# 16-head cross attentions with the exponentials turned in 103-row tiles over (head, key) and the values in 32-column tiles

**Profiler page.** How to read it: one execution, slowest core, us unless ns; L and a number is a source line. 1 busy time by engine, 2 the same in 40 slices (tenths; PEclk the granted TensorE clock), 3 DMA queues, 4 the chain that set the end, 5 groups by cost and what they waited for, 6 DMA issues and landing times. The chain is left out here.

```text
span 1880.1 us, 21585 instructions
## 1 busy us (share of the span) xinstructions
PE 1590.3 (85%) x7245; PEld 989.7 (53%) x7245; DVE 1209.1 (64%) x2558; ACT 915.9 (49%) x1633; POOL 429.5 (23%) x362
## 2 busy tenths in 40 slices
PE   4887699996999999978946996979798988699787
PEld 2443477773444444457823554867575755244443
DVE  5664699996566666637464454747686867666344
ACT  2665377783444444422322563436565655266422
POOL 3221233320000000003211221324342433322110
PEclk8899799999999999998775898979899989799879
DMA  6000101002232222200013000010000000300000
GB/s 205 18 1 1 68 35 45 34 1 68 64 72 67 68 68 68 67 4 1 1 45 67 1 1 7 1 45 35 22 34 23 23 1 1 67 1 1 1 1 11
DMA packets 28562, 63.13 MB, mean 34 GB/s; under 512 B 6667, under 2 KB 9125, under 8 KB 27941
## 3 DMA queue, kind: packets, MB, share of 16 engines
q1 hardware_dynamic: 28021, 60.59, 11.6%
q10 hardware_dynamic: 432, 1.18, 0.3%
HBM read 26.62 MB, written 0.52 MB: 14 GB/s over the span
## 5 line engine op out<-in xcount | busy, mean ns | idle before, releaser
L1154 DVE TENSOR_REDUCE neg_max<-bank 128x1 f32<-128x512 f32 (+3 forms) x384 | 216.6, 617 | 156.5 <-PE bank L1057 91.6
L1218 ACT ACTIVATE probs<-bank 128x512 f32<-128x512 f32 (+3 forms) x384 | 193.1, 544 | 130.3 <-PE bank L1088 77.6
L1732 PE MATMUL bank<-operands,KS 128*128 128x512 f32 x768 | 224.3, 401 | 12.8 <-DVE operands L1772 12.7
L1772 DVE TENSOR_TENSOR operands<-att_feat,operands 128x512 fp32r<-128x512 f32 x256 | 224.1, 875 | 0.5
L1782 DVE TENSOR_TENSOR att_feat<-att_feat,bank 128x512 f32<-128x512 f32 x256 | 175.2, 684 | 48.4 <-ACT att_feat L1756 38.7
L1715 PE MATMUL bank<-QM,KS 128*128 128x512 f32 x512 | 205.3, 405 | 0.0
L1057 PE MATMUL bank<-KS,QM 96*128 96x512 f32 (+3 forms) x384 | 167.2, 486 | 43.7 <-ACT KS L1208 36.6
L1040 POOL TENSOR_SCALAR KS<-att_feat,consts 96x512 fp32r<-96x512 f32 x72 | 111.4, 1563 | 307.3 <-PE bank L1088 153.8
L1088 PE MATMUL bank<-QM,KS 128*128 128x512 f32 (+3 forms) x384 | 153.2, 432 | 24.3 <-ACT QM L1199 22.1
L1732 PEld LDWEIGHTS bank<-operands,KS 128*128 128x128 f32 x768 | 140.4, 188 | 57.8 <-DVE operands L1772 29.1
L1744 ACT CAST operands<-att_feat 128x512 fp32r<-128x512 f32 x256 | 157.0, 613 | 9.7 <-DVE att_feat L1782 9.5
(11 more groups left out here) (300 smaller groups left out, 2774.2 us busy)
## 6 DMA issues: line engine op xcount, KB each, us to landing
probs<-in_experts SPq DMA_DIRECT2D x32, 512.0 KB, 3.1
KS<-operands SPq DMA_DIRECT2D x96, 128.0 KB, 2.4
att_feat<-operands SPq DMA_DIRECT2D x63, 128.0 KB, 3.0
sel<-operands SPq DMA_DIRECT2D x48, 128.0 KB, 2.4
QM<-operands SPq DMA_DIRECT2D x24, 128.0 KB, 2.4
gate_parts<-operands SPq DMA_DIRECT2D x24, 128.0 KB, 2.4
weights<-in_weights SPq DMA_DIRECT2D x1, 2560.0 KB, 16.4
weights<-in_weights SPq DMA_DIRECT2D x1, 1992.0 KB, 7.5
```

The costliest lines, as they stand in the source:

```text
L1154: ins = dve.tensor_reduce(o, bank[:, MX_BANKS[n % NX], 0:keys], X_AXIS, ALU.max, negate=True)
L1218: act.activation(probs[:, kt % 2, j, lo:S], bank[:, ST_BANKS[m % NS], lo:S], ACT.Exp, scale=scale).then_inc(*exp_done.up())
L1732: ins = pe.matmul(bank[:, 6 + hf, :], weight_part(n, w)[:, fs], h_part[:, m % 4, x, :].bitcast(F32R), start=False, stop=(n == first + expe ...
L1772: dve.tensor_tensor(h_part[:, i % 4, 1, :].bitcast(F32R), h_buf[:, i % 3, :], h_part[:, i % 4, 0, :], ALU.subtract).then_inc(*lo_ok.up())
```

**Old kernel.**

| | before |
|---|---|
| time, median of 3 runs | 1880.43 us (1877.49 to 1883.99) |
| profiled execution: time / span | 1881.86 us / 1880.1 us |
| mean granted TensorE clock | 0.905 |
| busy: PE, DVE, ACT, POOL | 1590.3, 1209.1, 915.9, 429.5 us |
| DVE L1447, mask multiply, one | 799 ns |
| DVE L1453, maxima, one | 783 ns |
| DVE L1454, subtraction, one | 1347 ns, 0.80 us where POOL is idle beside it |
| POOL L1483, fill, one | 1383 ns |
| ACT L1394, exponential, one | 717 ns |
| ACT L1403, copy of four turned heads, one | 574 ns |

**Computes.**

```python
q = (queries @ Wq.T).reshape(N, Qlen, HEADS, HEAD_DIM)
k = (keys @ Wk.T).reshape(N, Klen, HEADS, HEAD_DIM)
v = (values @ Wv.T).reshape(N, Klen, HEADS, HEAD_DIM)
energy = jnp.einsum('nqhd,nkhd->nhqk', q, k)
energy = jnp.where(mask == 0, jnp.float32(-1e+20), energy)
attention = jax.nn.softmax(energy / jnp.sqrt(jnp.float32(EMBED)), axis=3)
out = jnp.einsum('nhqk,nkhd->nqhd', attention, v).reshape(N, Qlen, EMBED)
return out @ Wo.T + bo
```

**Modification.** The two 16-head cross attentions go through a new function. The mask is turned into 0 or -2^100 in bf16 and added to the scores by PE. DVE takes the maxima and subtracts them, both from PSUM. PE turns 4 heads x 77 columns in three pieces of 103 columns (one column is in two pieces, and zero in the values of one). Values are laid block-diagonally over (head, key), and a second set of the same blocks holds ones, so that four tiles of 32 columns give the result and the sums in feature order, for two token tiles at once. The divisions run over 128 x 256. The diff, with the projections' copies and the names of signals left out:

```diff
--- before.py
+++ after.py
@@ -64,7 +64,7 @@
 CONSTS = [
     ("ident", 128), ("rot", 128), ("headmask", 16), ("sel", 16), ("marks", 4), ("stack", 4), ("causal_s", 128),
     ("causal_st", 128), ("l1_cos", 512), ("l1_sin", 512), ("l2_cos", 512), ("l2_sin", 512), ("l3_cos", 1),
-    ("l3_sin", 1),
+    ("l3_sin", 1), ("blocks", 96),
 ]
 
 
@@ -84,6 +84,11 @@
 K_AT, K_N = offsets(CONSTS)
 
 CAUSAL = -1.0e10
+MASKED = -2.0 ** 100
+CHUNK = 103
+CHUNK_AT = (0, 103, 205)
 
 
 def shape_constants():
@@ -122,6 +127,13 @@
     f3 = np.repeat(np.arange(H, dtype=np.float32)[:, None] * inv[None, :], 2, axis=1).reshape(P, 1)
     put("l3_cos", np.cos(f3))
     put("l3_sin", np.sin(f3))
+    blocks = np.zeros((P, 3, 32))
+    for j, a in enumerate(CHUNK_AT):
+        for r in range(CHUNK):
+            if j < 2 or r > 0:
+                head = (a + r) // SC
+                blocks[r, j, head * DH:head * DH + DH] = 1.0
+    put("blocks", blocks.reshape(P, 96))
     return k
 
 
@@ -1483,6 +1495,229 @@
                     pool.tensor_tensor(sc[:, i % 4, :, :], sc[:, i % 4, :, :],
                                        mask_of(neg, i).unsqueeze(1).broadcast_to([P, G, SC]), ALU.add
                                        ).then_inc(*filled.up())
+        signals.settle()
+    def headed_cross_stage(wname, bq, bk, bv, mask_src, scale, mask_tiles):
+        wq, wk, wv = (W(wname, 128 * i, 128 * i + 128) for i in range(3))
+        HB, NB, G = 4, 2, 8
+        N = 2 * NT
+        PAIRS = N // 4
+        ROW = HB * SC
...
+        at = [T]
+        def take(n):
+            at[0] += n
+            return flat[:, at[0] - n:at[0]]
+        kbd = take(B * H * SC).rearrange("p (b h k) -> p b h k", b=B, k=SC)
+        rep = y_feat[:, 0:B * ROW].rearrange("p (b h k) -> p b h k", b=B, k=SC)
+        rep_rows = rep.rearrange("p b h k -> p b (h k)")
+        v_bd = take(B * 3 * P).rearrange("p (b j n) -> p b j n", b=B, j=3)
+        k_ctx = o_feat[:, 0:B * SC]
+        raw_mask = hat_feat[:, 0:NT * SC].rearrange("p (t k) -> p t k", k=SC)
+        neg = o_feat[:, 160:160 + NT * SC // 2].bitcast(BF16).rearrange("p (t k) -> p t k", k=SC)
+        rs = take(HF)
+        ring = take(4 * G * SC)
+        sc = ring.rearrange("p (s h k) -> p s h k", s=4, k=SC)
+        sc_rows = ring.rearrange("p (s n c) -> p s n c", s=4, n=NB)
+        all_probs = probs[:, :, :, :].rearrange("p a b n -> p (a b n)")
+        homes = [all_probs[:, 768 * g:768 * g + 768] for g in range(5)] + [
+            k_feat[:, 0:768], o_tok[:, :, :, :].rearrange("p a b n -> p (a b n)")[:, 0:768], take(768)]
+        et = [home.rearrange("p (j q) -> p j q", j=3) for home in homes]
+        ones_bd = K("blocks").rearrange("p (j c) -> p j c", j=3)
+        def batch(i):
+            return i // 2 // QT
+        def columns(pair):
+            return slice(pair % 2 * 256, pair % 2 * 256 + 256)
+        def out_of(pair, kind):
+            return bank[:, 6 + pair % 2, kind * 256:kind * 256 + 256]
+        with nc.Block() as block:
+            @block.sync
+            def _(sp):
+                n, dst = mask_src(raw_mask)
+                sp.dma_start(dst, n).then_inc(*m_ld.up(16))
+            @block.tensor
+            def _(pe):
+                pe.matmul(bank[:, 4, 0:B * SC], wk, ctx_feat[:, :], start=True, stop=True).then_inc(*k_raw.up())
+                for hf in range(2):
+                    pe.matmul(bank[:, 2 + hf, :], wq, x_feat[:, hf * HF:(hf + 1) * HF], start=True, stop=True
+                              ).then_inc(*q_raw.up())
+                pe.wait_ge(*rep_ok.at(1))
+                for b in range(B):
+                    for j, a in enumerate(CHUNK_AT):
+                        ins = pe.matmul(bank[0:CHUNK, 5 + b, j * P:(j + 1) * P], rep_rows[:, b, a:a + CHUNK], wv,
+                                        start=True, stop=True)
+                    ins.then_inc(*v_raw.up())
+                def scores(i):
+                    t = i // 2
+                    if i < 2:
+                        pe.wait_ge(*kbd_first.at(i + 1))
+                        pe.wait_ge(*q_ok.at(i + 1))
+                    else:
+                        pe.wait_ge(*s_used.at(i - 1))
+                    if i == N // 2:
+                        pe.wait_ge(*kbd_second.at(1))
+                    for n in range(NB):
+                        h = i % 2 * G + n * HB
+                        pe.matmul(bank[:, 2 * (i % 2) + n, 0:ROW], q_feat[:, t * P:(t + 1) * P],
+                                  kbd[:, batch(i), h:h + HB, :], start=True, stop=False, skip_group_check=True)
+                    if i == 0:
+                        pe.wait_ge(*neg_ok.at(1))
+                    for n in range(NB):
+                        ins = pe.matmul(bank[:, 2 * (i % 2) + n, 0:ROW].rearrange("p (h k) -> p h k", k=SC),
+                                        identb[:, :],
+                                        neg[:, mask_tiles(t), :].unsqueeze(1).broadcast_to([P, HB, SC]),
+                                        start=False, stop=True, skip_group_check=True)
+                    ins.then_inc(*s_done.up())
+                def turn(i):
+                    pe.wait_ge(*e_done.at(i + 1))
+                    if i == 0:
+                        pe.wait_ge(*k_ok.at(1))
+                        pe.wait_ge(*v_ok.at(1))
+                    for n in range(NB):
+                        m = i * NB + n
+                        if m >= 2:
+                            pe.wait_ge(*et_used.at(m - 1))
+                        for j, a in enumerate(CHUNK_AT):
+                            ins = pe.transpose(bank[0:CHUNK, 4 + m % 2, j * P:(j + 1) * P],
+                                               sc_rows[:, i % 4, n, a:a + CHUNK], ident)
+                        ins.then_inc(*et_done.up())
+                def values(pair, r):
+                    kind, j = divmod(r, 3)
+                    if r == 0:
+                        pe.wait_ge(*et_used.at((4 * pair + 4) * NB))
+                        if pair == 0:
+                            pe.wait_ge(*v_ok.at(2))
+                        if pair >= 2:
+                            pe.wait_ge(*o_used.at(pair - 1))
+                    for g in range(4):
+                        rows32 = slice(32 * g, 32 * g + 32)
+                        w = ones_bd[0:CHUNK, j, :] if kind else v_bd[0:CHUNK, pair // 2, j, rows32]
+                        ins = pe.matmul(out_of(pair, kind)[rows32, :], w,
+                                        et[pair % 2 * 4 + g][0:CHUNK, j, :], start=(j == 0), stop=(j == 2))
+                    if r == 5:
+                        ins.then_inc(*o_done.up())
+                for k in range(N + 5):
+                    if k < N:
+                        scores(k)
+                    if 0 <= k - 2 < N:
+                        turn(k - 2)
+                    if k >= 6 and (k - 6) % 4 < 3:
+                        for r in range(2):
+                            values((k - 6) // 4, (k - 6) % 4 * 2 + r)
+            @block.scalar
+            def _(act):
...
+                def turned(i):
+                    pair, q = i // 4, i // 2 % 2
+                    if i % 4 == 0 and pair >= 2:
+                        act.wait_ge(*o_done.at(pair - 1))
+                    for n in range(NB):
+                        m = i * NB + n
+                        act.wait_ge(*et_done.at(m + 1))
+                        act.copy(et[pair % 2 * 4 + i % 2 * NB + n][0:CHUNK, :, q * P:(q + 1) * P],
+                                 bank[0:CHUNK, 4 + m % 2, 0:3 * P].rearrange("p (j q) -> p j q", q=P)
+                                 ).then_inc(*et_used.up())
+                for k in range(N + 2):
+                    if 0 <= k - 1 < N:
+                        i = k - 1
+                        act.wait_ge(*s_used.at(i + 1))
+                        act.activation(sc[:, i % 4, :, :], sc[:, i % 4, :, :], ACT.Exp, scale=scale
+                                       ).then_inc(*e_done.up())
+                    if 0 <= k - 2 < N:
+                        turned(k - 2)
+            @block.vector
+            def _(dve):
+                step = steps(dve, step_sig)
+                dve.wait_ge(*k_ok.at(1))
+                for half in range(2):
+                    h = half * G
+                    dve.tensor_tensor(kbd[:, 0, h:h + G, :], k_ctx[:, 0:SC].unsqueeze(1).broadcast_to([P, G, SC]),
+                                      K("headmask")[:, h:h + G].unsqueeze(2).broadcast_to([P, G, SC]), ALU.mult
+                                      ).then_inc(*kbd_first.up())
+                dve.wait_ge(*m_ld.at(16))
+                src, dst = mask_src(raw_mask)
+                n_tiles = src.shape[1]
+                dve.tensor_scalar(neg[:, 0:n_tiles, :], dst, 0.0, MASKED, ALU.is_equal, ALU.mult
+                                  ).then_inc(*neg_ok.up())
+                for b in range(B):
+                    dve.wait_ge(*v_raw.at(b + 1))
+                    v = bank[0:CHUNK, 5 + b, 0:3 * P]
```

(67 more changed lines are left out.)

**Outcome.** Change in run time: -4.2%.

| | before | after |
|---|---|---|
| time, median of 4 runs each | 1881.84 us (1877.49 to 1883.99) | 1801.78 us (1799.58 to 1804.46) |
| ratio | | 0.9578, 95% interval 0.9555 to 0.9601 |
| profiled span | 1880.1 us | 1802.7 us |

A forecast was written before the change was run, and what follows sets the result against it. The prediction took PE, busy throughout, to bound the steps of the two changed cross attentions. Gains of 25 us (steps), 11 us (heads) and 5 us (tails) summed to 41 us, giving 1839 us, range 1822 to 1857 us.

The forecast's parts named there:

- the loops: Steady steps of the two changed stages: 32 x 1.0 = 32 us gained at full clock, 25 us after waits.
- the heads: Each changed stage before its first exp: without POOL memsets, key spreading and a POOL pass, 5 to 6 us less.
- the tails: End of each changed stage, about half clock through 9-column matmuls: denser ones should hold the clock, 2 to 3 us gained.
- The price of PE's step: PE's steady step in the changed cross attentions: from 4.21 us to 1.28 + 0.3 + 0.85 + 0.75 = 3.2 us.
- waits: In the changed steps: waits for exp, its copies and the reciprocal burst cut the gain from 32 to 25 us.
- Who bounds the step: Steady step before the change, 4.21 us: PE busy throughout and the bound; DVE, ACT and POOL wait for it.
- the mask's move: Mask in PE's step: two added bf16 matmuls cost about 0.3 us; DVE drops the mask multiply.
- The value matmuls: Value work on PE: six rounds of four overlapping 32-column tiles per four steps, 0.5 us a round, 0.75 us a step.
- The way to slower: 32-column tiles run one after another, 0.43 us each: PE needs 5.0 us a step, 26 us lost, 1895 us; slower 0.03.

**Why the prediction was right or wrong.**

The forecast was 1839 us (1822 to 1857 us) and the kernel took 1801.8 us: the direction was right, the gain of 80 us was twice the forecast 41 us. I cut each of the two changed stages in its head (up to its first exponential), its loop (up to its 16th) and its tail. The forecast added up 25 us for the loops, 11 us for the heads and 5 us for the tails; the profiled executions show 43, 14 and 16 us, 73 us of the 77 us between their spans. So the terms that failed are the loops and the tails.

- **The price of PE's step.** Forecast 4.21 us before, 3.2 us after, a gain of 1.0 us in each of 32 steps; measured 4.11 us before (4.21 and 4.01 us in turn) and 2.86 us after, 1.25 us. The mis-sized term is scores, mask and transposes: 1.28 + 0.3 + 0.85 = 2.43 us forecast, 1.96 us measured in a step without value work. The durations of pipelined matmuls were added as the rows show them, but a following group starts before they end: the scores show 1.20 us and the mask's matmul starts 1.04 us after them, the transposes show 0.82 us and the next scores follow after 0.65 us. (The prediction gives 1.07 us to each set of four transposes; in its row that is the time of all eight, and its sum used it so.) The forecast then took 7 us off for waits, and there are none to take off: PE is busy for 38.92 of 38.94 us of the first loop. Step and waits are 40 of the 43 us that the loops gave; the remaining 3 us fit the stretches at a lower clock in the loops before (0.91 and 0.94, then 0.96 and 1.00), but that share was not measured alone.
- **Who bounds the step.** "PE is busy throughout; PE bounds them; DVE, ACT and POOL wait for it" failed in part. In the first loop before, PE was busy for 55.84 of 59.66 us; it waited 2.3 us before the first transposes and 0.3 to 0.6 us in six later steps for an exponential or a copy that hung on a chain of mask multiply (0.80 us), POOL's fill (1.38), maxima (0.78) and a subtraction that took 1.38 us while POOL ran and 0.80 us without it. With the mask added in one DVE pass, POOL silent and PE's program unchanged, the kernel before took 3.82 us a step instead of 4.11 us and was 25 us faster (ratio 0.9881, 0.9849 to 0.9914), though only 15 us of that lie in the two stages of the profiled executions. The forecast gave the mask's move only a price, 0.3 us a step on PE, and no gain in the loop.
- **The value matmuls.** The forecast had a round of four 32-column tiles at 0.5 us because tiles overlap, 0.75 us a step. Two rounds show 1.07 us and lengthen a step by 1.2 us, 0.9 us a step in the mean: the mechanism was right, the size a little low. That they overlap is worth a lot: with the same matmuls issued one column tile after the other, the kernel took 1840 us, 38 us more.
- **The tails.** Forecast 2 to 3 us a stage, measured 8.8 and 7.6 us (17.37 and 16.06 us before, 8.53 and 8.51 us after). The tail before ran at half clock throughout, 0.50, with PE busy for 15.80 of 17.37 us; that nearly all this PE time could halve was to be read from that. The reason given, matmuls of 9 columns, is not confirmed: 24 columns instead of 9 changed nothing (ratio 0.9985, tail still 0.50), and with the mask on TensorE the old 9-column matmuls ran a 10.6 us tail at 0.88. What decides the clock in the tail stays open.
- **The heads.** Forecast 5 to 6 us a stage, measured 6.4 and 7.5 us: the size held. That nothing else runs there is true only for the later part: the projections ran on PE beside the memsets, and then PE waited 4.65 us for the key spreading. Moving the mask alone gave 2.8 us a stage of this.
- **The way to slower**, tiles that don't overlap, did not occur, and priced at 26 us of loss it was too dark: even with the tiles made to run one by one the kernel stayed 38 us faster than before (ratio 0.9799, 0.9773 to 0.9824), since the gain of the shorter chain and the heads stayed.

The main cause, then, is twofold, and each half was switched on its own. Moving the mask off the DVE and POOL chain shortened the two stages by 29.6 us in the kernel before, and taking it back lengthened them by 36.4 us in the changed one. The new layout of values and sums in overlapping column tiles, with fewer transposes and a shorter head, gave 37 us without the mask's move. Together it is 73.4 us of the two stages. Nearly all that the layout gives hangs on the overlap: with the mask moved and the tiles issued one after the other the stages took 150.75 us, hardly less than the old layout with the mask moved, 152.89 us: what heads and loops gain there, 8 and 7 us, goes into longer tails. Part of both halves is the clock: it was 0.50 in the tails before and 0.99 to 1.00 after. What the six transposes instead of eight save was read from the traces and not tried alone.

**What to carry to other kernels.**

A PE that shows 94% busy can still lose time to another engine, if short waits come again and again (here 0.3 us of a 4.1 us step): look at the windows of that stage for idle time and a clock below 1.00 before calling PE the bound, and look for a second engine that slows the first (here POOL's pass made DVE's subtraction 1.38 us instead of 0.80 us). Take step times of pipelined matmuls from start to start, not as sums of durations. When two engines are both near the limit of a step, try each relief alone: here one gave 29.6 us, the other 37 us and both together 73.4 us, so leaving one out gave back about half.

**What the runs showed of the hardware.**

The granted clock of a tail followed the matmuls in it and also what went before, and neither alone explains all kernels. With 9 or 24 value columns and waits in the loop, the tails ran at 0.50 (four kernels; once 0.54). With 9 columns and a loop without waits, the clock stayed at 1.00 for the first 8 us of the first tail, 911 to 919 us. With 256-column tiles it was 0.96 to 1.00 in the tail even after a loop in which PE was busy for only 39.9 of 54.3 us. Once the clock had fallen, a PE busy without a gap did not bring it back in such a tail (before, 14.69 us from 915.36 to 930.05 us, all at 0.50). The Trainium skill, "TensorE: Matmul & The Clock Gate", says in "A second HAM failure mode: psum-queue depth-cycling" that frequent short idles of PE between groups of matmuls make its clock swing; the loops agree in the mean, 0.91 with waits and 1.00 without, but not step by step: before, from 875 to 910 us, the clock was 1.00 in spite of waits of 0.3 to 0.6 us. What decides in the tail stays open.
